# A two-layer graph network: mean stage by pairs of groups, four gather buffers and full-array edge-feature products in the first block

## The edit

In the first block 160 tiles of source rows are handled in 20 slots (before: 136 in 17), with four gather buffers instead of three. Edge features come in loads of one chunk into a ring of 5, 6 chunks to a slot, and each product uses all 128 rows and 128 columns of the array: the ring and the weights are zero outside the 4 rows and 96 columns that hold data. The reordering of the edge indices, which went through a DRAM copy and transposes, is now a set of products with selection matrices. In the mean stage the small VectorE operations for the layer-norm factors, and their square root, run once for two groups; normalising and all behind it lag two groups further behind aggregation; the remaining source rows go in 30 pieces of 8 tiles at three of eight positions of a step. A step has 8 groups instead of 4.

```diff
-EARLY = 34
-LATE = 3
-FOLD_SLOT = 13
+EARLY = 40
+FOLD_SLOT = 17
...
-    R4 = EPAD // (4 * P)
-    BT, RB, SLOTS_A = 2 * T, 3, EARLY // 2
-    PART, EACH = 4, 8
+    Q = P // T // 8
+    assert Q == T and 8 * T * Q == P
+    BT, RB, AR, SLOTS_A = 2 * T, 4, 5, EARLY // 2
+    PART, EACH = 1, 6
...
+        pick = sb("pick", [P, T, P])
+        column = sb("column", [P, P])
         one2, bound2, over2 = (sb(k, [1, ALLBINS]) for k in ("one2", "bound2", "over2"))
         got = sb("got", [P, RB, BT, ROW])
-        attr = sb("attr", [32 * RB, PART, CHUNK])
+        attr = sb("attr", [P, AR, PART * CHUNK])
+        w_wide = sb("w_wide", [P, P])
...
-                    r = q % RB
-                    wait(sp, e_mm, PART * (q - RB) + PART)
-                    sp.dma_start(attr[32 * r:32 * r + ED, :, :].rearrange("p k c -> p (k c)"),
+                    r = q % AR
+                    wait(sp, e_mm, PART * (q - AR) + PART)
+                    sp.dma_start(attr[0:ED, r, :],
                                  v.ea_t[:, q * PART * CHUNK:(q + 1) * PART * CHUNK]).then_inc(attr_in[r], 16)
...
-                sp.wait_ge(loaded, 64)
-                sp.dma_start(v.src_nat.rearrange("(g p k) -> p g k", p=P, k=T), sg.rearrange("p (g k) -> p g k", k=T)
-                             ).then_inc(ordered, 16)
-                sp.wait_ge(ordered, 16)
-                sp.dma_start(nat_s[:, :], v.src_nat.rearrange("(r c) -> r c", c=4 * P)).then_inc(nat_in, 16)
-                for q in range(RB, 10):
+                for q in range(AR, 28):
...
+                dve.memset(w_wide[:, :], 0.0)
+                dve.memset(attr[:, :, :], 0.0)
...
-                        dve.wait_ge(nat_in, 32)
-                        dve.tensor_copy(nat_df[:, :], nat_d[:, :])
-                        dve.tensor_copy(nat_sf[:, :], nat_s[:, :]).then_inc(nat_ready, 1)
+                        dve.wait_ge(ids, 7)
+                        for q in range(1, Q):
+                            rows = column[32 * q:32 * q + 32, :]
+                            op = dve.tensor_scalar(rows, rows, float(q * P), None, ALU.add)
+                        link(op)
+                        for k in range(T):
+                            dve.tensor_scalar(pick[:, k, :], column[:, :], float(k), None, ALU.is_equal)
+                        dve.tensor_copy(src4[:, :], sg).then_inc(pick_ready, 1)
...
-                        r = q % RB
-                        wait(pe, attr_in[r], 16 * (q // RB + 1))
+                        r = q % AR
+                        wait(pe, attr_in[r], 16 * (q // AR + 1))
                         wait(pe, e_relu, j - BANKS + 1)
-                        pe.matmul(ps_e[j % BANKS][0:C, 0:CHUNK], v.w_e[32 * r:32 * r + ED, :], attr[32 * r:32 * r + ED, j % PART, :],
+                        pe.matmul(ps_e[j % BANKS][:, 0:CHUNK], w_wide[:, :], attr[:, r, j % PART * CHUNK:(j % PART + 1) * CHUNK],
                                   start=True, stop=True).then_inc(e_mm, 1)
 
...
+                        pe.wait_ge(pick_ready, 1)
+                        tables = 0
+                        for out_, values in ((ps_d, dst4), (ps_s, src4[:, :])):
+                            for q in range(Q):
+                                rows = slice(32 * q, 32 * q + 32)
+                                for k in range(T):
+                                    m = pe.matmul(out_[:, q * EDGE_GROUPS:(q + 1) * EDGE_GROUPS], pick[rows, k, :],
+                                                  values[rows, :].rearrange("p (g k) -> p k g", k=T)[:, k, :],
+                                                  start=k == 0, stop=k == T - 1)
+                                m.then_inc(turned, 1)
+                                tables += 1
+                                pe.wait_ge(turned, tables)
...
-    U = 4
+    U = 8
...
+    BACK = 2
...
-            body(ROW_STEPS, False)
-            with engine.Fori(ROW_STEPS + 1, STEPS - 1) as i:
+            for i in range(ROW_STEPS, STEPS):
                 body(i, False)
-            body(STEPS - 1, False)
...
+                    for k in range(BT):
+                        tile = EARLY * T + n * BT + k
...
+                def variances(i, u):
+
+                    k = (U // H) * i + u // H
+                    m = [mom[:, ring(u), j, :] for j in range(8)]
+                    wait(dve, stats_chain, 4 * k + 2)
...
                 def factors(i, u):
-                    g = number(i, u)
-                    wait(dve, std_ready, g + 1)
-                    wait(dve, xn_ready, g - 1)
-                    dve.reciprocal(mine[:, u % H, 0:W], mom[:, u % H, 7, :]).then_inc(rstd_ready, 1)
-                    wait(dve, rstd_ready, g + 1)
-                    dve.scalar_tensor_tensor(mine[:, u % H, W:2 * W], mom[:, u % H, 2, :], -0.5, mine[:, u % H, 0:W], ALU.mult, ALU.mult
+                    k = (U // H) * i + u // H
+                    wait(dve, std_ready, k + 1)
+                    wait(dve, xn_ready, 2 * (k - 1))
...
                         make_x1(i, u)
-                        factors(i, u)
-                        if rows and u < LATE:
-                            row_stats(i, u)
+                        if u % H:
+                            variances(i, u)
+                        if rows and u in (0, 2, 5):
+                            row_stats(i, (u + 1) // 3 if u else 0)
                         if after(i, u, 2):
                             one_hot(*after(i, u, 2))
-                        if rows and u < LATE:
-                            row_factors(i, u)
+                        if u % H:
+                            factors(i, u)
+                        if rows and u in (0, 2, 5):
...
                     for u in groups(i):
-                        if before(i, u):
-                            products(*before(i, u))
+                        if before(i, u, BACK + 1):
+                            products(*before(i, u, BACK + 1))
                         if after(i, u):
                             aggregate(*after(i, u))
-                        if before(i, u):
-                            gram(*before(i, u))
-                        turn_rows(i, u)
+                        if before(i, u, BACK + 1):
+                            gram(*before(i, u, BACK + 1))
+                        if before(i, u, BACK):
+                            turn_rows(*before(i, u, BACK))
                 pipe(pe, step)
-                products(STEPS - 1, LAST - 1)
-                gram(STEPS - 1, LAST - 1)
...
+                def root(i, u):
+                    wait(act, var_ready, (U // H) * i + u // H + 1)
+                    act.activation(mom[:, ring(u), 7, :], mom[:, ring(u), 6, :], ACT.Sqrt, bias=v.eps[:, :]).then_inc(std_ready, 1)
+
                 def step(i, rows):
                     for u in groups(i):
-                        g = number(i, u)
-                        wait(act, var_ready, g + 1)
-                        act.activation(mom[:, u % H, 7, :], mom[:, u % H, 6, :], ACT.Sqrt, bias=v.eps[:, :]).then_inc(std_ready, 1)
-                        if before(i, u):
-                            outputs(*before(i, u))
-                        norm(i, u)
-                        if rows and u < LATE:
-                            row_root(i, u)
-                        turned(i, u)
-                        if rows and u < LATE:
-                            row_relu(i, u)
+                        if before(i, u, BACK + 1):
+                            outputs(*before(i, u, BACK + 1))
+                        if before(i, u, BACK):
+                            norm(*before(i, u, BACK))
+                        if u % H:
+                            root(i, u)
+                        if rows and u in (0, 2, 5):
+                            row_root(i, (u + 1) // 3 if u else 0)
+                        if before(i, u, BACK):
+                            turned(*before(i, u, BACK))
+                        if rows and u in (0, 2, 5):
+                            row_relu(i, (u + 1) // 3 if u else 0)
                 pipe(act, step)
-                outputs(STEPS - 1, LAST - 1)
+                for d in range(BACK, -1, -1):
+                    outputs(*at(STEPS - 1, LAST - 1, -d))
+                    if d:
+                        norm(*at(STEPS - 1, LAST - 1, 1 - d))
+                        turned(*at(STEPS - 1, LAST - 1, 1 - d))
```

More of the change, by code:

```diff
@@ L238, in start_phase @@
         ps_row = ps_e[0]
[L240 removed]
+        ids, consts, weights, pads = (sem(n) for n in ("ids", "consts", "weights", "pads"))
         loaded, chain, hot, crossed, moved, summed = (sem(n) for n in ("loaded", "chain", "hot", "crossed", "moved", "summed"))
[L242 to L245, removed]
+        pick_ready, turned, moved2 = (sem(n) for n in ("pick_ready", "turned", "moved2"))
+        e_mm, e_relu, e_stat, fold, e_std, c_sum, c_row = (sem(n) for n in (
+            "e_mm", "e_relu", "e_stat", "fold", "e_std", "c_sum", "c_row"))
```

(103 more changed lines are left out.)

79 lines of the change are left out of this document (42 added, 37 removed).

## What the kernel has to compute

```python
h = relu(layernorm(x))
x = x + segment_sum(h[src], dst) / max(degree, 1)          # "mean" layer

h = relu(layernorm(x))
def mlp(z, W, b, g, beta):                                 # batch norm over the rows
    z = relu(z @ W + b)
    return g * (z - mean(z)) * rsqrt(var(z) + 1e-5) + beta
node = mlp(h, W_node, b_node, g_node, beta_node)
edge = mlp(edge_attr, W_edge, b_edge, g_edge, beta_edge)   # edge_attr is 50000 x 4
msg  = mlp(concat(h[src], h[dst], edge), W_msg, b_msg, g_msg, beta_msg)
x = x + segment_sum(msg, dst) + node
```

## Where the time went without the edit

| | before |
|---|---|
| time, median of 3 runs (lowest to highest) | 1807.71 us (1794.79 to 1815.59) |
| profiled execution: its time, its span | 1790.94 us, 1789.0 us |
| mean granted TensorE clock, share of full | 0.871 |
| busy: TensorE / VectorE / ScalarE / GpSimd | 1403.1 / 1164.8 / 899.3 / 850.0 us |
| first block's gathers issued (L318) | 6.4 to 293.1 us |
| mean stage's products (L1667) | 324.7 to 1031.5 us |

### One profiled run, no edit

The page is one execution under the profiler, slowest core; times in us unless marked ns, Lnnn a source line. Parts: engine busy times, 40 slices in busy tenths (PEclk is TensorE's granted clock), DMA queues, the critical chain, the costliest instruction groups (busy, mean ns, idle before and its releaser), DMA issues. The chain is left out here.

```text
span 1789.0 us, 36883 instructions
## 1 busy us (share of the span) xinstructions
PE 1403.1 (78%) x8362; PEld 1057.7 (59%) x8362; DVE 1164.8 (65%) x4249; ACT 899.3 (50%) x2163; POOL 850.0 (48%) x810
## 2 busy tenths in 40 slices
PE   0798870888788877787778849899999999986990
PEld 0333220766667666666667626677777777765990
DVE  4862763777877787878876625566676676656450
ACT  0352553566656666666655514465666656644000
POOL 7653445434343443544440047767777777740000
PEclk9955555779988999999996958999999999998995
DMA  9111123656665666666674429999999999995999
GB/s 54 41 49 36 55 55 110 174 169 204 189 184 179 193 188 201 196 194 207 191 179 146 142 59 196 212 226 236 233 238 231 236 235 231 234 196 130 329 364 246
DMA packets 501454, 320.61 MB, mean 179 GB/s; under 512 B 371799, under 2 KB 473175, under 8 KB 501384
## 3 DMA queue, kind: packets, MB, share of 16 engines
q1 hardware_dynamic: 360038, 212.06, 46.3%
q10 hardware_dynamic: 115874, 68.62, 13.6%
q0 software_dynamic: 25472, 39.18, 11.2%
HBM read 179.22 MB, written 140.45 MB: 179 GB/s over the span
## 5 line engine op out<-in xcount | busy, mean ns | idle before, releaser
L1915 POOL DMA_INDIRECT gotmq<-pqy_tab,shared x396 | 411.3, 1039 | 249.5 <-issue 112.5
L1517 POOL DMA_INDIRECT gotmp<-in_x,src4mp x264 | 275.2, 1042 | 365.4 <-DMA edge_rows<-gotmp 289.2
L1667 PE MATMUL ps_omp<-w_cat,htmp 97*128 97x288 f32 x784 | 242.5, 458 | 68.4 <-ACT htmp L1720 68.4
L1648 PEld LDWEIGHTS ps_aggmp<-ermp,hotmp 96*128 96x128 f32 x1568 | 208.3, 207 | 48.7 <-issue 34.4
L1667 PEld LDWEIGHTS ps_omp<-w_cat,htmp 97*128 97x128 f32 x784 | 155.1, 208 | 133.2 <-ACT htmp L1720 74.5
L1648 PE MATMUL ps_aggmp<-ermp,hotmp 96*128 96x97 f32 x1568 | 205.5, 288 | 35.4 <-DVE hotmp L1573 35.4
L318 POOL DMA_INDIRECT gots<-in_x,x x136 | 159.9, 1176 | 129.5 <-DMA edge_rows<-gots 87.1
L2072 PE MATMUL ps_qmq<-qmq,hot_tmq 128*128 128x128 f32 x1056 | 156.3, 292 | 35.8 <-ACT hot_tmq L2134 33.9
L2072 PEld LDWEIGHTS ps_qmq<-qmq,hot_tmq 128*128 128x128 f32 x1056 | 131.0, 195 | 86.3 <-ACT hot_tmq L2134 79.4
L2121 ACT ACTIVATE efmq<-ps_efmq,cols 96x384 f32<-96x384 f32 x132 | 75.4, 571 | 157.4 <-PE ps_efmq L2040 157.4
L503 PE MATMUL ps_e0s<-attrs,w_e 4*96 4x500 f32 x100 | 95.0, 1050 | 73.6 <-ACT feats L562 44.2
(11 more groups left out here) (200 smaller groups left out, 2503.0 us busy)
## 6 DMA issues: line engine op xcount, KB each, us to landing
pqy_tab<-pqymp SPq DMA_DIRECT2D x98, 576.0 KB, 3.2
ermp<-edge_rows SPq DMA_DIRECT2D x392, 73.5 KB
ermq<-edge_rows SPq DMA_DIRECT2D x528, 49.0 KB
st_tab<-s_tmq ACTq DMA_DIRECT2D x66, 336.0 KB
s_tfin<-st_tab SPq DMA_DIRECT2D x66, 336.0 KB, 5.7
edge_rows<-gotmq ACTq DMA_DIRECT2D x66, 294.0 KB
qmq<-pqy_tab SPq DMA_DIRECT2D x66, 288.0 KB
ymq<-pqy_tab SPq DMA_DIRECT2D x65, 288.0 KB
```

What stands on the lines that cost most here:

```text
L1517: pool.indirect_dma_start(got[:, c, k, 0:C], None, v.x[:, :], bass.IndirectOffsetOnAxis(ap=src4[:, tile:tile + 1], axis=0)).then_inc(gathe ...
L1648: m = pe.matmul(ps_agg[:, c:c + A1], hot[:, u % H, w * SLOTS + r, :], er[:, u % H, w, r * ROW:r * ROW + A1], start=r == 0, stop=r == SLOTS ...
L1667: m = pe.matmul(ps_o[:, w * 512:w * 512 + 3 * C], ht[:, u % H, w * P:(w + 1) * P], v.w_cat[:, :], start=True, stop=True)
L1915: pool.indirect_dma_start(got[:, j % R, k, 0:C], None, p_rows[:, :], bass.IndirectOffsetOnAxis(ap=v.src3[:, c:c + 1], axis=0)).then_inc(ga ...
```

## On the chip

The edit saved 3.7% of the run time.

The changed kernel takes 1730.32 us (median of 4 runs, 1718.98 to 1740.05), the kernel before 1801.25 us beside it (4 runs, 1785.03 to 1815.59). The ratio is 0.963, 95% interval 0.952 to 0.975. The profiled execution took 1736.07 us and its span is 1734.2 us, at a mean granted clock of 0.894.

The account below looks back on a forecast made before the run. TensorE was taken to limit the first block, a ring between TensorE and ScalarE to remain in the mean stage. About 40 us from each, summed as about 75 us, went with a forecast of 1735 us, range 1685 to 1785.

Parts of the forecast that it names:

- Wide products bring the clock back: First block: full-width edge-feature products should bring TensorE's clock back from 0.52, halving product time to about 1 us a chunk.
- The first block gains 40 us: First block: it was to end near 255 us, against about 300, 40 us less.
- 45 us of setup: First block: some 45 us were to pass before its twenty slots.
- 20 slots of 10 us: First block: eight gathers of 1.01 us plus 0.26 of issue each make about 10 us a slot.
- The mean stage gains 40 us, 6.7 us a group: Mean stage: pairing and lag were to take a group from 7.1 to 6.7 us, 98 times 0.4, about 40 us.
- the 1.46 us a group: Mean stage: ScalarE's wait for the variances in each group, forecast to be won only in part.
- a warmer clock may give a few more: Mean stage: a warmer clock at its start might win a few us more; heavier load might cost some.
- The sum: Whole kernel: first block and mean stage together were to gain about 75 us, later stages staying as they are.
- The rival: First block's clock stays near half, so no earlier end; mean ring stalls; 1840 us. Slower by over 1%: 0.05.
- the bursts of row work stall the ring: Mean stage, part of the slower case: bursts of row work cost the ring half a us a group.

## Afterwards

### Why the prediction was right, and which of its terms were off

**The main cause.** The kernel got 71 us faster (1801 to 1730 us) because two stages got shorter. In the first block, 100 edge-feature products used 4 of the array's 128 rows, TensorE ran them at half clock, and they bounded the block. On all 128 rows, filled up with zeros, the granted clock between 150 and 250 us rose from 0.50 to 0.84 and a product instruction fell from 1.04 to 0.66 us; the block's last store came 22 us earlier (301.6 to 279.9 us), although it now handles 24 tiles more. With only the narrow products put back, clock and duration returned (0.50 and 1.04 us), the last store moved to 303.4 us, and the kernel took 1745.6 us. In the mean stage the new order took ScalarE's wait for the variances away: from the first block's last store to the stage's last product it took 697 us for 730, 33 us less. With the old mean stage put back behind the new first block the kernel took 1756.1 us. The two parts, 22 and 33 us, make the 55 us between the profiled executions.

How the 71 us of the medians divide is less certain. Put back singly, the narrow products cost 15 us and the old mean stage 26 us, and the interval of each ratio overlaps that of the changed kernel; the new first block alone took 1756.1 us for 1798.5 us of the kernel before in the same session, but its interval, 0.967 to 1.010, includes no gain at all. What is left of the 71 us was not measured by itself.

**"Wide products bring the clock back": right in kind, too high in size.** The forecast took the clock to full speed and a chunk to 1 us. The clock averaged 0.77 from 100 to 270 us, and a chunk took 1.3 to 1.5 us, at half clock 2.1. The array's height alone does it: with 128 rows and 96 columns the clock was 0.81. It did not stay up because TensorE now runs out of work: behind waits of some 3 us for a ReLU the next pairs of product instructions took 1.9 us again, as at the lower level, and then 1.0 us. The Trainium skill, "TensorE: Matmul & The Clock Gate", section "What's actually happening", has the gate set by how busy TensorE has been recently, and by it the narrow products, back to back, would have been warm. Here TensorE was busy 79.7 of 100 us with them at 0.50, and 68 of 100 us with the tall ones at 0.84. The measurement decides: being busy by the profile's count was not enough. One such fall in the changed kernel:

```profile
158.07 1.00 PE L507 MATMUL ps_e0s<-attrs,w_wides 128*128 128x500 f32 x2
159.09 1.08 PE L507 MATMUL ps_e1s<-attrs,w_wides 128*128 128x500 f32 x2
163.27 1.16 PE L507 MATMUL ps_e0s<-attrs,w_wides 128*128 128x500 f32 x2 [3.10 <-ACT feats L573]
164.22 1.87 PE L507 MATMUL ps_e1s<-attrs,w_wides 128*128 128x500 f32 x2
165.88 1.83 PE L507 MATMUL ps_e0s<-attrs,w_wides 128*128 128x500 f32 x2
167.55 1.01 PE L507 MATMUL ps_e1s<-attrs,w_wides 128*128 128x500 f32 x2
```

The durations go by the clock and not by the width: in the kernel before, three narrow pairs took 1.0 to 1.1 us at 89.3 to 92.1 us, right behind one-hot products on 128 rows, and 1.95 us again from 93.1 us. (The clock column needs care in the opening of a trace: it says 1.00 up to 80 us there, where the pairs took 1.95 us, so the mean clocks of whole executions, 0.871 and 0.894, are somewhat too high.)

**"The first block gains 40 us": it gained 22.** The forecast had the block end near 255 us, though its terms, 45 us of setup and 20 slots of 10 us, make 245. Both were wrong, in opposite directions. The setup was put at 45 us as before, but the first statistics start at 27.8 us, because the store of the reordered source indices is gone: it had taken 33.2 us to land and the gathers' data came behind it. The Trainium skill, "DMA: Bandwidth & Descriptors", section "Why small descriptors are slow (HBM only)", names a fixed cost of each small piece; the trace agrees, 200 KB in pieces of 16 bytes took 33.2 us and the plain load of the same table 2.5 us. Alone this was worth nothing: in the kernel before, with only the reordering exchanged, the last store stayed at 303.6 us and the time at 1788.9 us (ratio 1.001): TensorE at half clock bounded the block, and the selection products hold TensorE for 16 us where the transposes took 1.5 us. The changed kernel pays these 16 us too, from 90 to 106 us, and the forecast had no term for them. The other term is the slot. It was put at 10 us, the sum of its eight gathers; from the first statistics at 27.8 us to the last slot's at 273.2 us the 20 slots took 12.9 us each. GpSimd was busy 188.8 us with 160 gathers (1.18 us each, not 1.01), spent 45 us in issue and 26 us on buffers. From 100 to 240 us a gather took 0.95 us, so the long ones lie in the first 100 us, where 43 took 77.8 us. With three buffers instead of four the last store came at 291.1 us, and the kernel's time was 1726.9 us, no different within the spread of the runs.

**"The mean stage gains 40 us, 6.7 us a group": nearly the size, not by that sum.** Taking the variances off ScalarE's path worked, and as foreseen not all of the 1.46 us a group was won, because products, outputs, normalising, transposing and the ReLU of the transpose form a ring. ScalarE's order of work shows it in the changed kernel's timeline:

```profile
558.43 0.81 ACT L1741 ACTIVATE pqymp<-ps_omp 128x768 f32<-128x768 f32 x1 [2.46 <-PE ps_omp L1691]
559.14 0.48 ACT L1743 ACTIVATE pqymp<-ps_omp 128x384 f32<-128x384 f32 x1
559.51 1.53 ACT L1732 ACTIVATE xnmp<-x,minemp 128x96 f32 x4
560.94 0.29 ACT L1753 ACTIVATE mom_rmp<-mom_rmp,eps 128x8 f32<-128x8 f32 x1
561.77 0.59 ACT L1749 ACTIVATE htmp<-ps_tmp 96x512 f32<-96x512 f32 x1 [0.54 <-PE ps_tmp L1681]
562.29 2.97 ACT L1759 ACTIVATE gotmp<-gotmp,mom_rmp 128x96 f32<-128x96 f32 x8
565.17 0.79 ACT L1741 ACTIVATE pqymp<-ps_omp 128x768 f32<-128x768 f32 x1
...
571.38 0.82 ACT L1741 ACTIVATE pqymp<-ps_omp 128x768 f32<-128x768 f32 x1 [2.30 <-PE ps_omp L1691]
```

A group with a burst of eight ReLUs takes 6.74 us here (565.17 less 558.43) and the next one 6.21 us; the eight groups from 565.17 to 616.74 us take 6.45 us each. The forecast of 6.7 us had the ring too slow. It also had the old group too slow: four groups of the kernel before, from 612.38 to 640.15 us, took 6.94 us each, not 7.1. So 0.5 us a group was won, for 0.4 forecast.

The forecast multiplied its gain by all 98 groups, and that was too many. Behind the row work a group takes 6.23 us in both kernels, so pairing and lag win nothing there:

```profile
994.55 0.81 ACT L1712 ACTIVATE pqymp<-ps_omp 128x768 f32<-128x768 f32 x1 [1.11 <-PE ps_omp L1667]
...
1000.78 0.81 ACT L1712 ACTIVATE pqymp<-ps_omp 128x768 f32<-128x768 f32 x1 [1.11 <-PE ps_omp L1667]
```

```profile
904.09 0.81 ACT L1741 ACTIVATE pqymp<-ps_omp 128x768 f32<-128x768 f32 x1 [2.30 <-PE ps_omp L1691]
...
910.33 0.81 ACT L1741 ACTIVATE pqymp<-ps_omp 128x768 f32<-128x768 f32 x1 [2.30 <-PE ps_omp L1691]
```

An estimate from these times: 88 groups with row work and 10 without take 673 us in the kernel before, 80 and 18 take 628 us in the changed one, 45 us less, of which 39 are the new order and 6 the 24 tiles fewer. The products from first to last won 44 us (707 to 663). Their start lies 11 us further behind the first block (34.1 us after its last store, for 23.1), since the products now lag two groups more; with the old mean stage behind the new first block it was 24.1 us. That leaves 33 us.

Both profiled executions took some 35 us more than the estimate, and the largest part is stretches at the lower clock level, where a group takes 10.3 to 10.5 us: the clock was 0.70 from 800 to 900 us in the changed kernel and 0.83 from 500 to 600 us before. These stretches vary between executions of the same code. The new mean stage took 646, 650, 663 and 683 us from first to last product in four kernels, the old one 691, 691, 695 and 707 us in four. The two sets do not overlap, but the 33 us of this pair of executions is uncertain by some 20 us. One thing repeats in the six traces read for it: where the row work ends, one group takes 10 to 12 us, and the clock falls behind it (in the changed kernel the group at 778 us took 11.7 us, VectorE waited for edge rows in it, and the lower clock followed). What else sets off the stretches, and why they last as they do, was not tested. The forecast's "a warmer clock may give a few more" is not shown: with only the reordering exchanged, a kernel with the old first block's clock of 0.50, last store to last product took 714.1 us, and with the new first block ahead of the same mean stage 714.7 us.

**The sum** was given as 75 us, though its two terms of 40 make 80. It came close to the 71 measured in part by luck: by the profiled executions the first block was forecast 18 us too good, and the mean stage came within 7 us because too many groups met a gain per group too small and a later start. The two stages' 22 and 33 us make 55, and only the medians lie 71 us apart. The rival, that zero-filled rows leave the clock at half, is refuted by 0.84 against 0.50 and by the last store at 279.9 us. That the bursts of row work stall the ring is right in kind: a group with a burst takes up to 0.5 us more, in three groups of eight, which the gain elsewhere outweighs.

### What to carry to other kernels

When TensorE is busy and its granted clock is near half, look at how many rows of the array its products use: here, filling up with zero rows cost the products nothing (a pair takes 1.87 us at the lower clock with 4 rows and with 128) and gave back nearly two fifths of a product's duration. Then look at the waits between the products, behind which the clock fell again. A stage that TensorE bounds pays for work moved onto TensorE: what the new reordering won at the start it took back as products. Taking a wait away wins only what the next ring behind it leaves, so add up that ring (product, take, normalise, transpose, take) before multiplying the wait by the number of groups, and count only the groups in which the wait decides. Where a variant comes out slower than its stages allow, compare the stages that it did not touch, instruction queues included.

### What the runs showed that was not expected

The same message stage took 617.5 us behind one way of writing the mean stage's last steps, and 567.9 us when two of those steps were a loop. The kernel took 1802.25 us the first way and 1756.1 us the second; ten runs of the first (1794.55 to 1823.56 us) and four of the second (1748.92 to 1769.68 us) do not overlap. The instruction queues moved 64 packets during the slow message stage and 29 in the fast one, and VectorE waited 80.2 us in the slow one for loads of `ymq`, for 26.3 us with the loop and 36.3 us in the changed kernel:

```profile
DVE ymq L1998 <- DMA ymq<-pqy_tab: 80.2, 32, 10.2
```

Fetching instructions again in the loop, depending on the code ahead of it, fits both; that the fetches held up the loads is argued and not shown. It means that 46 us can hang on how an earlier stage is written out. By the first version alone the new first block would seem to gain nothing.
